# Down products of pairs 16 to 19 in split f32r form, with VectorE weighing the hidden values

## The edit

- Pairs 16 to 19: the down product is made as three f32r products over all 256 tokens. ScalarE casts h and the down weights to f32r (h_hi, wd_hi), GpSimd subtracts for the remainders (h_lo, wd_lo), each one pair behind. Pairs 20 and 21 stay in f32, over 256 tokens at once. All six accumulate in one PSUM tile, and the transposed acc is added to it.
- For pairs 16 to 21, Silu is written back to the gate's PSUM tile, and VectorE multiplies it by the routing row before it multiplies by up. GpSimd weighs no more.
- The last Silu waits for all downs, not for one half of the tokens.
- The router is made of two products for each half in place of three; logits, exponentials and reciprocals of the routing lie in PSUM.
- The remainder of w of pair 3 goes from VectorE to GpSimd; the first gate waits for its parts one by one; the transposed routing values are made at pair 6 (before: 10), ahead of the bias products.

```diff
-DVE_LO = (1, 3)
+DVE_LO = (1,)
 EXTRA = (10, 12, 14)
+
+ROWS, WHOLE = 16, 20
...
+PART_RING, WD_RING = 4, 5
 WARM_UP, WARM_MID, WARM_END = 10, 0, 2
 
-OTHER, BIAS, DENSE_T, Z, GRAM, KEYS, SCORES, MIX, FOLD, Z_T, OUT = 7, 9, 10, 10, 11, 12, 13, 17, 18, 19, 20
+OTHER, DENSE_T, BIAS, Z, GRAM, KEYS, SCORES, MIX, FOLD, Z_T, OUT = 7, 6, 9, 10, 11, 12, 13, 17, 18, 19, 20
...
+        h_hi = sb("h_hi", [P, PART_RING, 2 * T], F32R)
+        h_lo = sb("h_lo", [P, PART_RING, 2 * T], F32R)
+        wd_hi = sb("wd_hi", [P, WD_RING, 2, P], F32R)
+        wd_lo = sb("wd_lo", [P, WD_RING, 2, P], F32R)
...
+        def patterns(n):
+            a, b = (n - ROWS,) * 2 if n < E else (E - ROWS + g for g in cross_groups(n))
             if a == b:
-                return route[:, a:a + 1, cols].broadcast_to([P, 2, cols.stop - cols.start])
-            return route[:, a:b + 1, cols]
-
-
-        def weigh_cuts(n):
-            return [half(k) for k in range(CH)] if n == PAIRS - 1 else [slice(0, T)]
-
-        def weighed(m, k):
-            return m - E + 1 + (k if m == PAIRS - 1 else 0)
+                return route[:, a:a + 1, :].broadcast_to([P, 2, T])
+            return route[:, a:b + 1, :]
+
+        def routes_of(n):
+            return (n - ROWS if n < E else E - ROWS + max(cross_groups(n))) + 1
+
+
+        def strip_row(r):
+            return CROSS + r if r < E - ROWS else r - (E - ROWS)
+
+        def in_parts(m):
+            return ROWS <= m < WHOLE
...
+                    out, hi, lo = dst[:, b * T:(b + 1) * T], w_hi[:, w, k, b, :], w_lo[:, w, k, b, :]
+                    nc.tensor.matmul(out, hi, x2[:, 0, :], start=True, stop=False)
+                    if n == 0 and k == 0 and b == 0:
+                        pe.wait_ge(s_xlo, CH)
+                    nc.tensor.matmul(out, hi, x2[:, 1, :], start=False, stop=False)
+                    if k == 0 and b == 0:
+                        wait_lo(pe, n, 1)
+                    last = nc.tensor.matmul(out, lo, x2[:, 0, :], start=False, stop=True)
                 return last
 
             def gate(n):
                 if n >= GATE_RING:
-                    pe.wait_ge(s_silu, n - GATE_RING + 1)
+                    if n - GATE_RING < ROWS:
+                        pe.wait_ge(s_silu, n - GATE_RING + 1)
+                    else:
+                        pe.wait_ge(s_weigh, n - GATE_RING - ROWS + 1)
                 if n == 0:
-                    pe.wait_ge(s_xlo, CH)
-                wait_lo(pe, n, 1)
+                    pe.wait_ge(s_xhi, CH)
+                pe.wait_ge(s_whi, hi_count(n) - len(pieces(n)) + 1)
...
-            def down_cross(m, k, stop=False):
-                pe.wait_ge(s_weigh, weighed(m, k))
+                    nc.tensor.matmul(ffn_ps[:, half(k)], acc[:, k, :], ident[:, :], start=False, stop=False)
+
+
+            def down_rows(m):
+                if in_parts(m):
+                    pe.wait_ge(s_hlo, m - ROWS + 1)
+                    pe.wait_ge(s_wdlo, m - ROWS + 1)
+                else:
+                    pe.wait_ge(s_hid, m + 1)
                 for b in range(2):
-                    last = nc.tensor.matmul(ffn_ps[k], stage[:, m, 2, b, :],
-                                            h[:, m % H_RING, b * T + k * P:b * T + (k + 1) * P],
-                                            start=False, stop=(stop and b == 1))
-                return last
+                    tokens = slice(b * T, (b + 1) * T)
+                    if in_parts(m):
+                        wd, hh, hl = wd_hi[:, m % WD_RING, b, :], h_hi[:, m % PART_RING, tokens], h_lo[:, m % PART_RING, tokens]
+                        nc.tensor.matmul(ffn_ps, wd, hh, start=(m == ROWS and b == 0), stop=False)
+                        nc.tensor.matmul(ffn_ps, wd, hl, start=False, stop=False)
+                        last = nc.tensor.matmul(ffn_ps, wd_lo[:, m % WD_RING, b, :], hh, start=False, stop=False)
+                    else:
+                        last = nc.tensor.matmul(ffn_ps, stage[:, m, 2, b, :], h[:, m % H_RING, tokens], start=False, stop=(m == PAIRS - 1 and b == 1))
+                last.then_inc(s_rows, 1)
...
             def router():
                 pe.wait_ge(s_rt, 1)
                 for j in range(CH):
-                    last = product(misc[:, j * E:(j + 1) * E], x2[:, 0, half(j)], x2[:, 1, half(j)], rt2)
+                    parts = misc[:, 2 * j * E:2 * (j + 1) * E]
+                    nc.tensor.matmul(parts, x2[:, 0, half(j)], rt2.rearrange("p s e -> p (s e)"), start=True, stop=False)
+                    last = nc.tensor.matmul(parts[:, 0:E], x2[:, 1, half(j)], rt2[:, 0, :], start=False, stop=True)
                 last.then_inc(s_logit, 1)
...
-                if n == E + CROSS_LAG:
-                    turn_acc()
                 for m in downs_after(n):
-                    if m < E:
+                    if m < ROWS:
                         down_own(m)
                     else:
-                        for k in range(CH):
-                            down_cross(m, k)
+                        down_rows(m)
+                if n == ROWS + CROSS_LAG:
+                    turn_acc()
                 if n == DENSE_T:
                     dense_transpose()
                 if n == BIAS:
@@ -396,10 +420,8 @@
                     transpose_z()
                 if n == OUT:
                     att_out()
-            for k in range(CH):
-                for m in LATE:
-                    last = down_cross(m, k, stop=(m == PAIRS - 1))
-                last.then_inc(s_ffn[k], 1)
+            for m in LATE:
+                down_rows(m)
...
+                if S_RING <= n < ROWS:
                     act.wait_ge(s_hid, n - S_RING + 1)
-                nc.scalar.activation(s_buf[:, n % S_RING, :], gate_ps[n % GATE_RING], ACT.Silu).then_inc(s_silu, 1)
+                g = gate_ps[n % GATE_RING]
+                nc.scalar.activation(s_buf[:, n % S_RING, :] if n < ROWS else g, g, ACT.Silu).then_inc(s_silu, 1)
+
+            def split_down_hi(m):
+                act.wait_ge(s_wload[m], 16)
+                if m - WD_RING >= ROWS:
+                    act.wait_ge(s_rows, m - WD_RING - ROWS + 1)
+                nc.scalar.copy(wd_hi[:, m % WD_RING, :, :], stage[:, m, 2, :, :]).then_inc(s_wdhi, 1)
+
+            def split_h_hi(m):
+                act.wait_ge(s_hid, m + 1)
+                if m - PART_RING >= ROWS:
+                    act.wait_ge(s_rows, m - PART_RING - ROWS + 1)
+                nc.scalar.copy(h_hi[:, m % PART_RING, :], h[:, m % H_RING, :]).then_inc(s_hhi, 1)
...
+                if in_parts(n - 1):
+                    split_h_hi(n - 1)
+                    split_down_hi(n - 1)
...
+            act.wait_ge(s_rows, PAIRS - ROWS)
             for k in range(CH):
-                act.wait_ge(s_ffn[k], 1)
-                nc.scalar.activation(yT[:, half(k)], ffn_ps[k], ACT.Silu).then_inc(s_y, 1)
+                nc.scalar.activation(yT[:, half(k)], ffn_ps[:, half(k)], ACT.Silu).then_inc(s_y, 1)
...
-            def weigh(n):
-                pool.wait_ge(s_hid, n + 1)
-                pool.wait_ge(s_route, max(cross_groups(n)) + 1)
-                hn = h[:, n % H_RING, :].rearrange("p (b t) -> p b t", b=2)
-                for cols in weigh_cuts(n):
-                    nc.gpsimd.tensor_tensor(hn[:, :, cols], hn[:, :, cols], patterns(n, cols), ALU.mult
-                                            ).then_inc(s_weigh, 1)
+            def split_down_lo(m):
+                pool.wait_ge(s_wdhi, m - ROWS + 1)
+                if m - WD_RING >= ROWS:
+                    pool.wait_ge(s_rows, m - WD_RING - ROWS + 1)
+                nc.gpsimd.tensor_tensor(wd_lo[:, m % WD_RING, :, :], stage[:, m, 2, :, :],
+                                        wd_hi[:, m % WD_RING, :, :].bitcast(F32), ALU.subtract).then_inc(s_wdlo, 1)
+
+            def split_h_lo(m):
+                pool.wait_ge(s_hhi, m - ROWS + 1)
+                if m - PART_RING >= ROWS:
+                    pool.wait_ge(s_rows, m - PART_RING - ROWS + 1)
+                nc.gpsimd.tensor_tensor(h_lo[:, m % PART_RING, :], h[:, m % H_RING, :],
+                                        h_hi[:, m % PART_RING, :].bitcast(F32), ALU.subtract).then_inc(s_hlo, 1)
...
-                if n >= E:
-                    weigh(n)
+                if in_parts(n - 1):
+                    split_h_lo(n - 1)
+                    split_down_lo(n - 1)
...
+            def weigh(n):
+                dve.wait_ge(s_silu, n + 1)
+                dve.wait_ge(s_route, routes_of(n))
+                s, g = (buf.rearrange("p (b t) -> p b t", b=2) for buf in (s_buf[:, n % S_RING, :], gate_ps[n % GATE_RING]))
+                nc.vector.tensor_tensor(s, g, patterns(n), ALU.mult).then_inc(s_weigh, 1)
+
             def hidden(n):
                 dve.wait_ge(s_up, n + 1)
-                dve.wait_ge(s_silu, n + 1)
-                if n >= H_RING:
+                if n < ROWS:
+                    dve.wait_ge(s_silu, n + 1)
+                else:
```

(136 more changed lines are left out.)

## What the kernel has to compute

```
def reference(x, norm_w, norm_b, qkv_w, qkv_b, proj_w, proj_b, router_w, gate_w, up_w, down_w):
    # x (4, 512, 128); 16 experts, F = 352, TOP_K = 8
    xn = _layernorm(x, axis=-1)
    s = _L0_attn_ref(xn, norm_w, norm_b, qkv_w, qkv_b, proj_w, proj_b)
    g = _silu(_L0_ffn_ref(xn, router_w, gate_w, up_w, down_w))
    return x + s * g

def _L0_ffn_ref(hidden_states, router_w, gate_w, up_w, down_w):
    x = hidden_states.reshape(-1, H)
    logits = x @ router_w.T
    topk_vals, topk_idx = jax.lax.top_k(logits, TOP_K)
    topk_w = jax.nn.softmax(topk_vals, axis=-1)
    dense_w = jnp.zeros((T, E), dtype=x.dtype).at[jnp.arange(T)[:, None], topk_idx].add(topk_w)
    g = jnp.einsum('th,efh->etf', x, gate_w)
    u = jnp.einsum('th,efh->etf', x, up_w)
    h = jax.nn.silu(g) * u
    out_e = jnp.einsum('etf,ehf->eth', h, down_w)
    out = jnp.einsum('te,eth->th', dense_w, out_e)

def _L0_attn_ref(x, norm_w, norm_b, qkv_w, qkv_b, proj_w, proj_b):
    # layernorm, qkv; then attention over channels, one head
    w = jax.nn.softmax(jnp.einsum('ncq,nck->nqk', q, k * scale), axis=2)
    a = jnp.einsum('nqk,nck->ncq', w, v).reshape(B, L, D)
    return a @ proj_w.T + proj_b + x
```

## Where the time went without the edit

| what | before |
|---|---|
| time, median of 3 runs (lowest to highest) | 70.24 us (70.0 to 70.26) |
| the profiled execution | 70.04 us, span of its slowest core 68.3 us |
| granted TensorE clock, cores | 0.996 to 1.000 |
| PE, PEld busy | 92%, 90% of the span |
| DVE, ACT, POOL busy | 63%, 44%, 57% |
| chain that ended last | PE 76%, DMA 8%, DVE 8% |
| PE matmul L238 idle before | 0.4 us for POOL's w_lo, 0.3 us for DVE's w_lo |
| w_hi cast on ACT, w_lo subtract on POOL, 128x256 | 0.35 us, 0.73 us |
| fold and its bias on DVE (L677, L678) | 0.35 us, 0.15 us |
| ACT Silu of yT (L469), DVE product (L688), mean of one | 277 ns, 292 ns |

### One profiled run, no edit

How to read it: one execution, slowest core, us unless ns; L and a number is a source line. 1 busy time by engine, 2 the same in 40 slices (tenths; PEclk the granted TensorE clock), 3 DMA queues, 4 the chain that set the end, 5 groups by cost and what they waited for, 6 DMA issues and landing times.

```text
span 68.3 us, 1457 instructions; the slowest of 8 cores (67.5 to 68.3 us)
## 1 busy us (share of the span) xinstructions
PE 63.1 (92%) x508; PEld 61.3 (90%) x508; DVE 43.0 (63%) x122; ACT 29.8 (44%) x61; POOL 38.8 (57%) x45
## 2 busy tenths in 40 slices
PE   3995999899999999999999999999999999999920
PEld 3994999799999999999989988999998999999910
DVE  1146899996644659668996666786999544340330
ACT  0706466692463276326834823475333335030110
POOL 5144361599535087989960998179406789808000
PEclk9999999999999999999999999999999999999999
DMA  0858999999988999999982000000000000000011
GB/s 0 170 113 229 259 332 292 288 349 298 158 101 253 290 333 353 328 337 355 345 315 102 5 0 0 0 0 0 10 0 0 5 0 10 0 0 0 0 38 38
DMA packets 5015, 9.74 MB, mean 143 GB/s; under 512 B 656, under 2 KB 2192, under 8 KB 5008
## 3 DMA queue, kind: packets, MB, share of 16 engines
q1 hardware_dynamic: 4720, 9.57, 47.2%
q10 hardware_dynamic: 288, 0.07, 0.5%
HBM read 9.51 MB, written 0.13 MB: 141 GB/s over the span
## 4 chain that ended last, share of the span: by engine, by line
PE 76%; DMA 8%; DVE 8%; issue 2%; SPq 2%; ACT 1%
PE psum L271 20%; PE psum L238 15%; PE psum L239 13%; PE psum L240 13%; PE psum L286 8%; DMA stage<-w_all 8%; DVE w_lo L185 2%; PE psum L334 2%; DVE lr L581 2%; PE psum L352 1%; PE psum L280 1%; PE psum L361 1%; PE psum L311 1%; SPq L216 1%; SPq L217 1%
## 5 line engine op out<-in xcount | busy, mean ns | idle before, releaser
L185 POOL TENSOR_TENSOR w_lo<-stage,w_hi 128x512 fp32r<-128x512 f32 (+1 forms) x21 | 26.0, 1253 | 14.6 <-ACT w_hi L415 14.5
L238 PE MATMUL psum<-x,w_hi 128*128 128x256 f32 x88 | 26.8, 304 | 0.6 <-POOL w_lo L185 0.4
L240 PE MATMUL psum<-x,w_lo 128*128 128x256 f32 x88 | 24.8, 282 | 0.0
L239 PE MATMUL psum<-x,w_hi 128*128 128x256 f32 x88 | 24.8, 282 | 0.0
L545 DVE TENSOR_TENSOR h<-s_buf,psum 128x512 f32<-128x512 f32 x22 | 15.0, 686 | 11.1 <-PE psum L240 9.9
L421 ACT ACTIVATE s_buf<-psum 128x512 f32<-128x512 f32 x22 | 13.1, 596 | 19.5 <-PE psum L240 19.5
L238 PEld LDWEIGHTS psum<-x,w_hi 128*128 128x128 f32 x88 | 16.7, 190 | 1.3 <-DVE x L615 0.5
L271 PE MATMUL psum<-stage,h 128*128 128x128 f32 x128 | 16.9, 275 | 0.0
L239 PEld LDWEIGHTS psum<-x,w_hi 128*128 128x128 f32 x88 | 16.8, 191 | 0.0
L240 PEld LDWEIGHTS psum<-x,w_lo 128*128 128x128 f32 x88 | 16.7, 190 | 0.0
L415 ACT CAST w_hi<-stage 128x512 fp32r<-128x512 f32 (+1 forms) x24 | 13.5, 581 | 6.9 <-DMA stage<-w_all 6.9
(11 more groups left out here) (106 smaller groups left out, 42.9 us busy)
## 6 DMA issues: line engine op xcount, KB each, us to landing
stage<-w_all SPq DMA_DIRECT2D x20, 384.0 KB, 14.9
stage<-w_all SPq DMA_DIRECT2D x2, 256.0 KB, 5.5
col_sb<-columns SPq DMA_DIRECT2D x1, 322.0 KB, 10.2
stage<-w_all SPq DMA_DIRECT2D x2, 128.0 KB, 4.2
x_sb<-x SPq DMA_DIRECT2D x1, 128.0 KB, 10.3
bqk_bc<-bias_row SPq DMA_DIRECT2D x1, 128.0 KB, 12.8
xT_sb<-xT SPq DMA_DIRECT2D x1, 128.0 KB, 14.5
outT<-yT SPq DMA_DIRECT2D x2, 64.0 KB, 1.6
```

The source lines that it names most:

```text
L185: eng.tensor_tensor(cut(w_lo, c % W_RING, piece), cut(stage, c, piece), cut(w_hi, c % W_RING, piece).bitcast(F32), ALU.subtract).then_inc( ...
L238: nc.tensor.matmul(dst, hi, pair[:, 0, :], start=True, stop=False)
L239: nc.tensor.matmul(dst, hi, pair[:, 1, :], start=False, stop=False)
L240: return nc.tensor.matmul(dst, lo, pair[:, 0, :], start=False, stop=True)
```

## A guess before measuring

TensorE was taken to bound the kernel where the change acts: downs -0.8, start -0.7, waits +1.3, tail +0.6 us sum to +0.4, so 70.6 us, 8 times in 10 between 69.4 and 71.6.

## On the chip

Run time went up by 1.3%.

The changed kernel takes 71.13 us (median; 70.85 in its fastest run), the kernel before 70.25 us beside it. The ratio is 1.0132 (95% interval 1.0101 to 1.0164): 0.93 us slower, where 0.36 us more was forecast. The medians take in one slower execution of each kernel; the ratio and the 0.93 us go by the others alone.

What follows compares the result with a forecast made beforehand.

Steps and rivals of the forecast that it cites:

- The down products of the last six pairs get 0.8 us shorter: TensorE's downs: four f32r pairs save 0.18 us each, two f32 pairs 0.04 each, 0.8 us less in all.
- The waits cost 1.3 us: TensorE's transposes of z wait for VectorE's fold until 57.1 us: 1.3 us more, the mix's 0.7 among them.
- The step that weighing pair 16 ahead of the softmax sum delays the mix by 0.69 us: VectorE's weighing of pair 16 takes 0.69 us ahead of the softmax sum; the mix comes that much later.
- ScalarE's casts delay Silu of pair 18, and with it the fold: After the mix's copy, ScalarE's casts for pair 16 (0.58 and 0.35 us) precede Silu of pair 18, until 55.2 us.
- GpSimd just keeps up: GpSimd's subtracts, 1.25 and 0.73 us a pair: those of pair 19 end 0.3 us before TensorE wants them.
- The end, where both token halves now wait for all down products, costs 0.6 us: In the tail both token halves end together; one more Silu and product (0.28 + 0.29 us) show: 0.6 us more.
- The start gives 0.7 us: At the start: two router products (0.2), the wait for VectorE's w_lo (0.3), earlier first gate (0.2): 0.7 us less.
- The strongest way to the other side: VectorE and ScalarE catch up before the fold, only 0.5 us lost there: 69.8 us; no chance of its own given.

## Review

### Why the prediction was right on the sign and the range, and wrong in one term

The changed kernel is 1.3% slower (71.13 against 70.25 us) though its down products are cheaper. The main cause is VectorE: it multiplies the Silu values of pairs 16 to 18 by the routing values (weighs them) in 0.69 us each, in the very stretch in which it also makes the attention's softmax sum and fold. TensorE waits for both: for the sum at the mix, its product with the softmax probabilities, and for the fold at the transposes of z, the normalised tokens. Together the two products' delays are 1.13 us. With VectorE's weighings, of pairs 16 to 21, left out, and everything else of the change kept, the stretch from the attention's gram products to the last down took 29.39 us instead of 30.20, and the kernel 0.96 us less (timed apart from the change, each against the kernel before). The second cause is the end: with one line added to the kernel before, so that the first Silu of the result waits for both token halves, the last add came 0.62 us later and the kernel took 0.5 us more.

Point by point, what was forecast and what was found:

- **The down products of the last six pairs get 0.8 us shorter.** Right. From the chain, the downs of pair 16 and those behind the last up took 0.89 + 4.51 us before and 0.72 + 3.92 us after, 0.76 us less. The four f32r pairs give nearly all of it. Undoing the split alone, with the weighings kept, lengthened the part behind the transposes of z by 0.57 us and shortened the part ahead of them by 0.29.
- **The waits cost 1.3 us.** Right, a little too high: the transposes of z came 1.13 us later against the attention's gram products. The step that weighing pair 16 ahead of the softmax sum delays the mix by 0.69 us measured 0.79.
- **ScalarE's casts delay Silu of pair 18, and with it the fold.** Right, but they are not enough by themselves. Silu of pair 18 ended at 55.14 us (forecast 55.2), and VectorE stood idle for it for 0.21 us. With the casts and GpSimd's subtracts behind them taken away and the weighings kept, the transposes of z came 3.70 us behind the mix in place of 3.99, against 3.63 before: they cost 0.29 of those 0.36 us. Without the weighings they cost none of it, since the transposes of z stood 3.64 us behind the mix with all casts in place. The second wait needs both.
- **GpSimd just keeps up.** Right. Its last subtract for pair 19 ended at 62.94 us, TensorE took it up at 63.2, and there was no wait. It is the next limit, though: without the weighings TensorE came earlier and its weight load idled 0.30 us ahead of pair 19's down products, right behind GpSimd's last subtract.
- **The end, where both token halves now wait for all down products, costs 0.6 us.** Right: 0.62 us on every core.
- **The start gives 0.7 us (two router products less, no wait for VectorE's w_lo, an earlier first gate).** This term was mis-sized, and it is most of the gap between the forecast 0.36 us and the measured 0.93. The start of the change alone, put into the kernel before, gave 0.37 us (0.08 to 0.66), and in the profile of the changed kernel the slowest core reached the gram products 0.07 us later than before. The terms were added up from waits and products of one core. The wait for VectorE's w_lo, 0.3 of the 0.7 us, stood on only four of the eight cores before. And what TensorE gained on core 5 it lost to other engines: the cast for pair 3 began at 11.42 us after 1.39 us of waiting for DMA (10.84 before), so w_lo came later and TensorE waited 0.4 us for it. At the gram products it was ready at 35.28 us, 0.27 earlier than before, and then waited 0.34 us for VectorE's z. Four of the eight cores waited 0.3 to 0.5 us there, where none had in the kernel before. Why the whole change keeps less of this gain than its start alone is not shown: with the start alone no core waited for z, while two did in the kernel before with only its last wait changed. The change also makes the transposed routing values at pair 6, which was not run by itself.

The measured terms add up to the result within the noise: +0.42 us (gram products to last down) and +0.62 (tail) are 1.04. With the start's 0.37 us off that leaves 0.67, where 0.93 was measured (0.71 to 1.15), and the start's own interval is 0.08 to 0.66.

The strongest way to the other side, that VectorE and ScalarE catch up before the fold, did not happen, but was close at hand. With the softmax sum ahead of the first weighing and the transposes of z one pair later, the same work ran without either wait: the stretch was 29.14 us, 1.06 us shorter than in the change and 0.64 us shorter than before, and the kernel took 0.8% less than before (0.5 to 1.2). So the two waits come from the order of the work, and not from its amount. This kernel also has the change's start and end, and its order was not run with the split undone, so how much of the 0.64 us the f32r form gives is not shown by it; in the order of the change the form was worth 0.26 us.

Moving the softmax sum alone gave only 0.33 of that 1.06 us. The wait for the mix went, but that for the transposes of z grew from 0.2 to 0.9 us.

Page "Perfetto Trace Analysis" of the Trainium skill, section "Optimization Strategy", says to find the gaps of the engine that limits and the semaphore behind each, and then to make those dependencies start sooner or finish faster. This case agrees: the gap of 0.8 us at the mix and that of 0.2 us at the transposes of z led to VectorE's weighings. The runs showed besides that the first gap hid another 0.6 us of the second: with the first gone, the transposes of z came 4.63 us behind the mix in place of 3.99.

### What to carry to other kernels

Before work is moved to an engine with slack, list that engine's instructions in the very stretch and ask what others wait for behind them: VectorE was 63% busy over the span, but 6.1 of 8.2 us between the softmax and the transposes of z, and 7.6 with the weighings, and that is where TensorE's two waits came from. If the work must go there, put the products that another engine waits for ahead of it, and move the consumer back as well; the first of the two alone gave 0.3 us here, both gave 1.1. A gain at the start of a kernel on eight cores that is added up from one core's waits is to be discounted: in one profile of each kernel half a microsecond in the mean of the cores was 0.1 us on the slowest, and the time fell by 0.4.

### What the runs showed of the hardware

An elementwise VectorE instruction on 128x32 values took 1.07 us in the kernel before, with both inputs in SBUF, while GpSimd was subtracting from 9.12 to 10.42 us; the two ended within 0.04 us of each other. On the eight cores it took 0.58 to 1.07 us, and ended 0.04 to 0.06 us behind GpSimd's subtract on each. Core 5, timeline before:

```profile
9.12 1.30 POOL L185 TENSOR_TENSOR w_lo<-stage,w_hi 128x512 fp32r<-128x512 f32 x1 [1.61 <-ACT w_hi L415]
...
9.39 1.07 DVE L581 TENSOR_TENSOR lr<-lr,lg 128x32 f32<-128x32 f32 x1
```

After the change one of its inputs lies in PSUM, GpSimd subtracts at the same time, and it took 0.19 us, on every core:

```profile
9.07 1.29 POOL L192 TENSOR_TENSOR w_lo<-stage,w_hi 128x512 fp32r<-128x512 f32 x1 [2.05 <-ACT w_hi L437]
...
9.61 0.19 DVE L641 TENSOR_TENSOR lr<-lr,psum 128x32 f32<-128x32 f32 x1
```

Page "SBUF — State Buffer" of the Trainium skill, section "Who interferes with whom", has this as a rule: a VectorE instruction with two SBUF inputs contends with a GpSimd instruction that reads SBUF, and one with at most one such input does not. The two rows agree. What those 0.9 us are worth to the whole kernel was not measured by itself; the start of the change, of which they are a part, gave 0.37 us.

The wait listed before a matmul can be too short, since the ends of matmuls are modelled. With the softmax sum moved ahead of the weighing the mix came 0.99 us earlier, against the gram products, when its listed wait of 0.78 us was gone; in the kernel before it has no listed wait at TensorE, but 0.2 us at the weight load. Distances between starts of two instructions of the same engine were steadier than the waits: within 0.1 us over eight cores.
